# A fused deformable convolution and mixture of experts: a new order of the opening stage, tables cleared by a transfer, eight slots of inner values

**Profiler page.** One profiled execution on the slowest core, in us unless ns is written; L12 is line 12 of the kernel. 1 busy time (PEld: TensorE's weight loads), 2 busy tenths in 40 slices (PEclk: granted clock), 3 DMA queues, 4 the chain that ended last, 5 costly groups with the idle time before them and its releaser, 6 DMA issues. The chain is left out here.

```text
span 325.0 us, 8745 instructions
## 1 busy us (share of the span) xinstructions
PE 283.9 (87%) x3417; PEld 192.4 (59%) x3417; DVE 244.0 (75%) x720; ACT 256.6 (79%) x489; POOL 124.3 (38%) x127
## 2 busy tenths in 40 slices
PE   8779798858789899799999898899969999986894
PEld 3453466535458665476677665565658677765562
DVE  5979979999968989567688999355956742498365
ACT  2674978799796899987978899979858788894563
POOL 5031423502642514036366150080938625177130
PEclk9975999999999999899999999999989999997999
DMA  7310000000000000000000000000000000000000
GB/s 164 91 32 0 2 3 3 2 2 0 2 3 3 3 2 2 0 2 8 3 11 2 2 0 2 3 3 8 2 10 2 1 2 10 2 3 9 0 2 16
DMA packets 5638, 3.39 MB, mean 10 GB/s; under 512 B 5073, under 2 KB 5278, under 8 KB 5534
## 3 DMA queue, kind: packets, MB, share of 16 engines
q1 hardware_dynamic: 5598, 2.84, 3.9%
HBM read 2.04 MB, written 0.52 MB: 8 GB/s over the span
## 5 line engine op out<-in xcount | busy, mean ns | idle before, releaser
L827 DVE TENSOR_TENSOR prod<-ga_ps,wx 128x480 f32<-128x480 f32 x96 | 62.0, 651 | 43.9 <-PE ga_ps L1492 43.7
L1490 PE MATMUL ga_ps<-v_all,wk 128*128 128x80 f16 x576 | 80.1, 203 | 8.3 <-DVE prod L827 8.3
L515 POOL TENSOR_TENSOR prod<-prod 128x960 f32<-128x960 f32 (+1 forms) x20 | 38.6, 1930 | 125.2 <-DVE prod L827 125.2
L1239 ACT ACTIVATE wk<-zh_ps 128x512 f16<-128x512 f32 x108 | 65.1, 603 | 19.8 <-PE zh_ps L1456 18.5
L1492 PE MATMUL ga_ps<-v_all,wk 128*128 128x80 f16 x576 | 80.2, 203 | 0.0
L1491 PE MATMUL ga_ps<-v_all,wk 128*128 128x80 f16 x576 | 80.2, 203 | 0.0
L1490 PEld LDWEIGHTS ga_ps<-v_all,wk 128*128 128x128 f16 x576 | 57.0, 99 | 22.4 <-issue 14.9
L1244 ACT ACTIVATE wk<-zl_ps 128x512 f16<-128x512 f32 x108 | 65.0, 602 | 0.0
L1491 PEld LDWEIGHTS ga_ps<-v_all,wk 128*128 128x128 f16 x576 | 57.6, 100 | 6.0
L1492 PEld LDWEIGHTS ga_ps<-v_all,wk 128*128 128x128 f16 x576 | 57.9, 100 | 0.0
L1456 PE MATMUL zh_ps<-tab,sel_hi 128*128 128x512 f16 x108 | 41.7, 386 | 8.6 <-ACT wk L1239 7.7
(11 more groups left out here) (277 smaller groups left out, 605.5 us busy)
## 6 DMA issues: line engine op xcount, KB each, us to landing
h_all<-in_W SPq DMA_DIRECT2D x1, 512.0 KB
w_s<-in_W SPq DMA_DIRECT2D x1, 512.0 KB
x_tok<-in_x SPq DMA_DIRECT2D x1, 384.0 KB, 4.0
out_dram<-x_tok SPq DMA_DIRECT2D x6, 64.0 KB, 1.6
w_high<-w_high SPq DMA_DIRECT2D x1, 256.0 KB, 2.8
const<-in_table SPq DMA_DIRECT2D x1, 218.0 KB, 3.1
vec<-in_vectors SPq DMA_DIRECT2D x1, 132.5 KB
x_tok<-in_x SPq DMA_DIRECT2D x1, 128.0 KB, 2.3
```

Of the source, the lines that this page charges most:

```text
L515: then(pool.tensor_tensor(p[:, 0:3, :], p[:, 0:3, :], p[:, 3:6, :], ALU.add))
L827: dve.tensor_tensor(prod[q % 2][:].rearrange("p k n -> p (k n)")[:, f * PB * NV:(f + 1) * PB * NV] .rearrange("p (n c l) -> p n c l", n=PB ...
L1239: act.activation(wk[n % WR][:, 0, :], zh_ps[:], ACT.Relu, scale=W_SCALE).then_inc(s_wkh, 1)
L1490: pe.matmul(to, w_h, high, start=True, stop=False)
```

**Starting point.**

- median of three runs: 325.26 us (324.44 to 325.99)
- the profiled execution: 326.79 us, its span 325.0 us
- granted TensorE clock, mean: 0.962
- PE, DVE, ACT, POOL busy: 283.9, 244.0, 256.6, 124.3 us
- first feature transposes of TensorE (line 1445): 31.95 us after the start
- first weights of chunk 0 (line 1456): 34.66 us after the start
- column weights of chunk 0 (line 815): 37.69 us, 1.66 us long

**Computes.**

```python
def reference(x, ...):                      # x: 8 x 16 x 16 x 64, float32
    u  = layernorm(x)                       # over the 64 channels
    xp = u @ w_in + b_in                    # the image that is sampled
    x1 = gelu(layernorm(depthwise_conv3x3(u) + dw_bias) * ln_gamma + ln_beta)
    offset = x1 @ w_off + b_off             # 8 groups x 9 taps x 2 per pixel
    mask   = softmax(x1 @ w_mask + b_mask)  # over the 9 taps
    px, py = pixel + tap + offset
    samp = bilinear_gather(pad(xp), px, py) # 8 channels of a group, 9 taps
    x = x + sum_taps(samp * mask) @ w_out + b_out
    t = x.reshape(8, 256, 64)
    z = layernorm(t)
    w = two largest of softmax(z @ Wr + br), normalised
    for e in range(8):                      # ln_g, ln_b, W1, b1, W2, b2 per expert
        y[e] = gelu((z * ln_g[e] + ln_b[e]) @ W1[e] + b1[e]) @ W2[e] + b2[e]
    return t + sum_e(w[e] * y[e])
```

**Modification.**

- `HR`, the slots of `h_all`, goes from 4 to 8; the raw W1 keeps to the first part of it.
- The rows for the taps are loaded ahead of the constants, on a semaphore of their own, and TensorE's first transpose waits for them and no longer for the other weights.
- The image tables `v_all` of chunks 1 to 3 were cleared by three memsets of GpSimd. They are now cleared by one transfer that repeats a cleared tile. Three other memsets of GpSimd come right behind `conv_rstd(0)`, ahead of `input_rstd(1)`.
- The maximum and the subtraction for the taps' softmax leave `positions` and `clamps` and become `tap_logits`, which in the opening stage runs behind `products(0)`. `input_norm(1)` goes into chunk 0, and `hats(0)` ahead of `tap_weights(0)`. `selection_rows()` comes ahead of `input_stats(1)`.
- ScalarE computes the distances and the first table ahead of `tap_exp(0)`, behind a one-element Exp.
- TensorE's `bias_product` (eight matmuls) goes into chunk 0, one at a place; `image_t(0, 0)` comes ahead of `conv_t(0)`; the numbers of `keep_clock` matmuls are new, and some are bound to the distances.
- All tables of places have new numbers.

```diff
-HR = 4
+HR = 8
-PE_MIDDLE = {"input_t": 0, "convolve": [4, 6, 6.5, 7.5], "project": 5, "image_t": [9.5, 11.5], "conv_t": 13.5,
...
+PE_MIDDLE = {"input_t": 0, "convolve": [4, 6.5, 6.5, 7.5], "project": 5, "image_t": [9.5, 12], "conv_t": 13.5,
...
-POOL_MIDDLE = {"tap_tree": [15.5, 19, 22, 35.5], "combine": [33, 35.5], "conv_rstd": 16.5, "inner_rstd": 0.5,
-               "input_rstd": 31.5}
+POOL_MIDDLE = {"tap_tree": [16.5, 22.5, 25.5, 34.5], "combine": [27, 35.5], "conv_rstd": 21, "inner_rstd": 14,
+               "input_rstd": 34}
...
-FILL = [16, 10, 10, 3]
+FILL = [9, 3, 14, 9, 11, 2]
...
             sp.dma_start(x_tok[:, 0:TP, :], x_d[:, 0:TP, :]).then_inc(s_x, 16)
+            sp.dma_start(rows_in[0:K2, :], taps.rearrange("o (k c) -> (o k) c", k=K2)).then_inc(s_rows, 16)
+            sp.dma_start(rows_in[K2:K2 + 2, :], biases.rearrange("o (n c) -> (o n) c", n=2)).then_inc(s_rows, 16)
             sp.dma_start(const[:], table).then_inc(s_tab, 16)
             sp.dma_start(aff[:], affine).then_inc(s_wa, 16)
-            sp.dma_start(rows_in[0:K2, :], taps.rearrange("o (k c) -> (o k) c", k=K2)).then_inc(s_wa, 16)
-            sp.dma_start(rows_in[K2:K2 + 2, :], biases.rearrange("o (n c) -> (o n) c", n=2)).then_inc(s_wa, 16)
...
+            sp.wait_ge(s_still, 1)
+            sp.dma_start(v_all[:, 2 * VW:].rearrange("p (n r) -> p n r", r=VW // 2),
+                         still[:, 0:VW // 2].unsqueeze(1).to_broadcast([P, 2 * (B - 2), VW // 2])).then_inc(s_vz_rest, 16)
...
             conv_rstd(0)
-            input_rstd(1)
-            pool.wait_ge(s_x_rstd, 2)
-            pool.wait_ge(s_feat, 1)
+            pool.wait_ge(s_c_rstd, 1)
             pool.memset(samp_t[C:C + 1, :], 1.0)
             pool.memset(zn_high[C:NR, :], Z_SCALE)
             pool.memset(w1_low[C:NR, :].bitcast(F32), 0.0).then_inc(s_zero, 1)
             pool.wait_ge(s_zero, 3)
-            for b in range(2, B, 2):
-                ins = pool.memset(v_all[:, b * VW:(b + 2) * VW].bitcast(F32), 0.0)
-            ins.then_inc(s_vz, 1)
+            input_rstd(1)
...
+            def tap_logits(a):
+
+                logit = taps_of(a)[1]
+                link(dve.tensor_reduce(mx[:], logit, axis=AX.X, op=ALU.max))
+                for t in range(TP):
+                    ins = dve.tensor_tensor(by_tap(es)[:, t, :, :, :], logit[:, t, :, :, :].rearrange("p q g k -> p q k g"),
+                                            mx[:, t, :, :].unsqueeze(2).to_broadcast([P, Q, K2, 2]), ALU.subtract)
+                ins.then_inc(s_es, 1)
...
             conv_norm(0)
+            selection_rows()
             dve.wait_ge(s_x_rest, N_X)
             input_stats(1)
-            selection_rows()
             positions(0)
             clamps(0)
             cells(0)
             rows(0)
             fractions(0)
             products(0)
-            input_norm(1)
+            tap_logits(0)
             edges(0)
+            hats(0)
             tap_weights(0)
-            hats(0)
             column_weights(0)
...
+            act.activation(warm[:, 1:2], still[:, 0:1], ACT.Exp)
+            distances(0)
+            table_out(0, 0)
             tap_exp(0)
-            distances(0)
-            for r in range(2):
-                table_out(0, r)
+            table_out(0, 1)
...
-            keep_clock(ga_ps[0][:], FILL[2])
+            keep_clock(ga_ps[0][:], FILL[3])
             pe.wait_ge(s_ident, 2)
+            image_t(0, 0)
             conv_t(0)
-            image_t(0, 0)
             image_t(0, 1)
             pe.wait_ge(s_zero, 2)
             offsets(0)
-            bias_product()
-            keep_clock(ga_ps[0][:], FILL[3])
+            keep_clock(ga_ps[0][:], FILL[4])
+            for l in range(LOC):
+                pe.wait_ge(s_dist, l + 1)
+                keep_clock(ga_ps[0][:], FILL[5])
             for r in range(2):
                 features_t(0, r)
```

More of the change, by code:

```diff
@@ L49 @@
 ROUND = 1.5 * 2.0 ** 23
[L53 to L59, removed]
-             "outputs_out": [31.5, 31]}
@@ L61 @@
[L61 to L65, removed]
@@ L66 @@
-POOL_FIRST = {"tap_tree": [0, 12.5, 28.5, 35], "combine": [35.5, 22.5], "conv_rstd": 12, "inner_rstd": 21.5,
-              "input_rstd": 28.5}
-PE_MIDDLE = {"input_t": 0, "convolve": [4, 6, 6.5, 7.5], "project": 5, "image_t": [9.5, 11.5], "conv_t": 13.5,
-             "offsets": 15.5, "table": [30.5, 35.5], "samples_t": 3, "project_out": 4, "experts_t": 8, "router": 10.5,
+PE_FIRST = {"input_t": 3, "convolve": [7, 8.5, 9.5, 10.5], "project": 6.5, "image_t": [10, 11.5], "conv_t": 14,
+            "offsets": 15.5, "table": [24.5, 25], "samples_t": 12, "project_out": 8, "experts_t": 12.5, "router": 10,
+            "expert_in": [7.5, 15.5, 28, 42.5, 44.5, 50.5, 52.5, 67, 71, 76, 77.5, 78, 78, 81.5, 82, 92.5],
+            "expert_out": [11.5, 11.5, 13.5, 17, 19, 20.5, 23, 24], "outputs_t": [17, 25.5], "b2": 19,
+            "bias_product": [0, 0, 0, 3.5, 4.5, 4.5, 5.5, 5.5]}
@@ new lines @@
+ACT_FIRST = {"pad_image": 3.5, "project_high": 7.5, "image_out": 10.5, "conv_gelu": 14.5, "tap_exp": 19.5,
+             "distances": 22.5, "samples_out": 6, "zn_out": 17, "router_exp": 8,
+             "hidden": [4.5, 15.5, 27.5, 35, 35.5, 40, 47.5, 52, 62, 63, 65, 66.5, 66.5, 67, 67.5, 75],
+             "outputs_out": [31.5, 31]}
+DVE_FIRST = {"input_stats": 22, "input_norm": 29.5, "input_low": 1.5, "conv_stats": 10, "project_low": 8, "conv_norm": 13,
+             "image_out": 11.5, "positions": [15, 17.5, 15], "rows": [18, 18, 18, 22], "edges": 20, "hats": 23.5,
+             "tap_weights": [24, 26], "lane_sum": [9.5, 9.5, 17.5, 18.5, 28, 30, 2, 3.5], "residual": 4.5,
+             "inner_norm": 12, "zn_low": 2, "route": [4, 13, 14.5], "expert_weights": 14.5, "b2": 18.5, "bias_rows": 4.5,
+             "router_parts": 1, "w1_low": [7, 8.5, 14, 26.5], "outputs_in": [17.5, 9.5], "second_stats_": 0,
+             "second_norm": 0}
@@ L70 @@
+POOL_FIRST = {"tap_tree": [4, 14, 23, 31], "combine": [35.5, 22.5], "conv_rstd": 10, "inner_rstd": 21.5, "input_rstd": 27}
+PE_MIDDLE = {"input_t": 0, "convolve": [4, 6.5, 6.5, 7.5], "project": 5, "image_t": [9.5, 12], "conv_t": 13.5,
+             "offsets": 15.5, "table": [30.5, 35.5], "samples_t": 3, "project_out": 4, "experts_t": 8, "router": 11,
              "expert_in": [11, 13, 13.5, 14.5, 16.5, 18.5, 19.5, 21, 23, 24, 25.5, 26, 28, 29, 30, 31],
-             "expert_out": [17.5, 19, 20, 23, 27, 28, 30.5, 32.5], "outputs_t": [25.5, 35.5], "b2": 35}
@@ L72 @@
-ACT_MIDDLE = {"pad_image": 0.5, "project_high": 5.5, "image_out": 10.5, "conv_gelu": 14.5, "tap_exp": 17.5,
+             "expert_out": [17.5, 19, 20, 23, 27.5, 29.5, 30.5, 32.5], "outputs_t": [25.5, 35.5], "b2": 35}
+ACT_MIDDLE = {"pad_image": 0.5, "project_high": 6.5, "image_out": 10.5, "conv_gelu": 14.5, "tap_exp": 17,
               "distances": 20.5, "samples_out": 3.5, "zn_out": 8.5, "router_exp": 16.5,
-              "hidden": [12.5, 12.5, 14.5, 15.5, 18.5, 19.5, 19.5, 21.5, 23.5, 25, 25.5, 26.5, 28.5, 29.5, 30.5, 31.5],
+              "hidden": [12.5, 12.5, 14.5, 15.5, 18.5, 19, 19.5, 21.5, 24.5, 25, 25.5, 26.5, 28.5, 29.5, 30.5, 31.5],
@@ L75 @@
               "outputs_out": [23.5, 32.5]}
[L76 to L80, removed]
@@ L81 @@
-POOL_MIDDLE = {"tap_tree": [15.5, 19, 22, 35.5], "combine": [33, 35.5], "conv_rstd": 16.5, "inner_rstd": 0.5,
-               "input_rstd": 31.5}
+DVE_MIDDLE = {"input_stats": 1.5, "input_norm": 27, "input_low": 0.5, "conv_stats": 7.5, "project_low": 7,
+              "conv_norm": 9.5, "image_out": 10.5, "positions": [15.5, 16.5, 15.5], "rows": [18.5, 19, 19.5, 26],
+              "edges": 19.5, "hats": 21.5, "tap_weights": [28, 34], "lane_sum": [10, 13.5, 19, 19, 26.5, 27.5, 0.5, 0.5],
+              "residual": 4, "inner_norm": 4.5, "zn_low": 9, "route": [10.5, 11, 11.5], "expert_weights": 19.5, "b2": 16.5,
+              "bias_rows": 4.5, "router_parts": 12.5, "w1_low": [8, 9.5, 11, 17], "outputs_in": [23.5, 35]}
@@ L87 @@
-           "half_project_out": 50.5, "half_experts_t": 56, "half_router": 62.5}
+           "offsets": 13.5, "table": [37, 27], "samples_t": 4.5, "project_out": 5, "experts_t": 11, "router": 16.5,
+           "expert_in": [17.5, 19.5, 20, 22, 24.5, 27.5, 28.5, 29.5, 31.5, 35, 36, 36.5, 40.5, 40.5, 43.5, 46.5],
+           "expert_out": [22.5, 26, 32, 32, 44, 44, 48, 48], "outputs_t": [34.5, 53.5], "b2": 25, "half_samples_t": 49.5,
+           "half_project_out": 50.5, "half_experts_t": 57, "half_router": 61.5}
@@ L88 @@
 ACT_LAST = {"pad_image": 8, "project_high": 9, "image_out": 1.5, "conv_gelu": 24.5, "tap_exp": 23.5, "distances": 27.5,
-            "samples_out": 5, "zn_out": 11.5,
-            "hidden": [18.5, 19.5, 20.5, 22.5, 25, 27.5, 29, 30, 33.5, 35, 36, 38, 41, 42, 44, 46],
-            "outputs_out": [32.5, 48.5], "half_samples_out": 49, "half_zn_out": 55.5}
+            "samples_out": 4, "zn_out": 11,
```

(71 more changed lines are left out.)

5 lines of the change are left out of this document (1 added, 4 removed).

**After the run.** The kernel now needs 2.4% less time.

The changed kernel takes 318.04 us (median of four runs, 317.41 to 318.86), the kernel before 325.62 us in the same comparison. The ratio is 0.9758, 95% interval 0.9727 to 0.9788, so it is 2.4% faster. That is 7.9 us of 325.62 us; the medians differ by 7.6 us. The profiled execution took 318.64 us, its span is 316.9 us.

What follows compares the result with a forecast made beforehand. The opening stage's dependent chain was taken as the main bound, VectorE as chunk 0's limit, with PE, ACT and DVE taking turns later. 325.3 - 3.0 (VectorE) + 0.5 (memsets) - 2.0 (later chunks) = 320.8 us, between 316.5 and 324.8 us.

Steps and rivals of the forecast that it cites:

- The first weights of chunk 0 come 4.0 us earlier: Opening stage: four savings on the dependent chain sum to 4.0 us for the first weights, which had started at 34.66 us.
- TensorE at its full clock makes the offsets 1.7 us shorter: Opening stage: earlier image transposes and new filler keep TensorE fed, so the offset matmuls, 3.25 us before, take 1.7 us less.
- The bias product off TensorE's way gives 0.8 us: Opening stage: the 6.99 us bias product no longer holds TensorE, features follow the last product at once, about 0.8 us.
- The softmax's two operations off VectorE's way give 1.0 us: Opening stage: maximum and subtraction leave VectorE's road to the features, 0.65 us for the subtraction, together about 1.0 us.
- The rows for the taps come 0.5 us sooner: Opening stage: the rows for the taps arrive about 0.5 us sooner.
- VectorE gains 3 us in all: Opening into chunk 0: VectorE is busy 19.20 of 20 us there, so only its own earlier start counts, 3 us.
- Without the clearing beside it the second norm takes 1.0 instead of 2.29 us: Second norm, moved into chunk 0: without GpSimd's clearing beside it, about 1.0 us rather than 2.29 us.
- Three memsets beside the convolution's norm cost 0.5 us: Opening stage: GpSimd's three memsets now run beside the convolution's norm on the path and may cost it 0.5 us.
- The later chunks give 2 us through slots and places: Later chunks: eight slots and new places remove some TensorE and ScalarE waits, 2 us over three chunks, with the least certainty.

**Why the prediction was right, and where its terms were not.**

The prediction was 320.8 us, between 316.5 and 324.8 us; the kernel takes 318.04 us. The direction was right, and the time lies inside the range, 2.8 us below the forecast. There are two main causes of the gain. The new opening stage lets the four chunks begin earlier: with it alone, and old places of the later chunks and four slots behind it, the kernel takes 322.48 us, 0.9879 of before. The new places of the last chunk shorten it from 66.5 to 63.0 us: with them put back the kernel takes 321.12 us. Step by step:

**The first weights of chunk 0 come 4.0 us earlier.** They come 4.3 us earlier (30.34 instead of 34.66 us), by the terms that were forecast: 0.9 us from the rows, 1.6 us from the offsets, 0.8 us from the softmax's two operations, 0.7 us from the bias product, and 0.2 us from feature transposes at the full clock.

**TensorE at its full clock makes the offsets 1.7 us shorter.** In the profiled executions the term held: 3.25 us at a granted clock of 0.50 became 1.70 us at 1.00 (1.2 and 2.4 GHz). It is on the way of VectorE, which had waited 1.56 us for the offsets and now doesn't wait. The reason given, the order of the transposes, failed: with that order put back the offsets took 1.73 us behind a wait of 2.02 us, and the kernel 318.44 us. Before, the clock had fallen behind a wait of 1.81 us. Nor does the program alone decide it: of two kernels with the same instructions up to there, one had a clock of 1.00 and offsets of 1.70 us, the other 0.50 and 3.16 us. The offsets ran at the full clock in seven of the nine profiled kernels with the new opening or parts of it, so that the profiled execution shows this term in full is partly luck. The mean granted clock was 0.949 to 0.972 in all 27 executions of the kernel before that ran beside the experiments, and 0.981 to 1.000 in the four of the changed kernel, so the change as a whole keeps the clock up more; which part of it does stays open. The page "TensorE: Matmul & The Clock Gate" of the Trainium skill (What's actually happening) says that the point of transition varies with the phase in which a kernel starts; the two equal openings at 1.00 and 0.50 agree with it without showing it.

**The bias product off TensorE's way gives 0.8 us.** It gave 0.7 us to the first weights, as the features now follow the last product after 0.06 us instead of 0.77 us, and nothing to the kernel. With the bias product between offsets and features again, and the old filler numbers and order of transposes around it, it took 5.53 us and the first weights came 1.4 us later, but the kernel took 317.85 us. Earlier weights help only until VectorE has its column weights, and those set the start of the weighing. The product is also not gone: in chunk 0 its first six matmuls stand between the first and the second weights, where ScalarE waits 1.83 us.

**The softmax's two operations off VectorE's way give 1.0 us.** Half right. They delay the features by 0.8 us, but they must run ahead of the column weights in either order, so on VectorE itself they move nothing that counts. With them and the second norm back at their old places the first weighing came 1.0 us later, by waits of VectorE for ScalarE's exponential (0.44 us) and for the first gathers (0.58 us), as the features were 1.9 us late; 1.0 us of this was filler at a clock of 0.74. How much of it is theirs was not separated, and the time of the kernel (319.48 us, ratio 0.9769) doesn't settle it.

**The rows for the taps come 0.5 us sooner.** It was 0.9 us: the copy of the transposed rows starts at 6.60 instead of 7.50 us.

**VectorE gains 3 us in all.** It gained 5.1 us up to its column weights (37.69 to 32.60 us) and 4.7 us up to the first weighing (40.53 to 35.78 us). The parts of the 5.1 us, read from the two timelines: 0.9 us from the rows; 1.6 us from the offsets, since the positions start 2.6 us earlier in all; 0.9 us from the norm, which moved behind the column weights and so returns ahead of the first weighing; and 1.7 us from operations that GpSimd's memsets no longer stretch, 1.3 us in `edge_a` (1.55 to 0.30 us) and 0.4 us in one of 128x32 (0.63 to 0.18 us). But chunk 1 starts only 2.8 us earlier, and 4.0 us where the clock stayed at 1.00 in chunk 0. So the 3 us came out nearly right for what reaches the end, but not by the reason given, that VectorE is the limit of chunk 0: it now waits for TensorE's gathers there, 4.3 us instead of 1.0 us from 35 to 88 us.

**Without the clearing beside it the second norm takes 1.0 instead of 2.29 us.** It took 0.98 us, but the clearing had not run beside it. The norm ran from 31.10 to 33.39 us and three small memsets of GpSimd from 31.30 to 33.33 us, the clearing from 33.40 us on. Moving those three ahead freed the norm and `edge_a`; of the 1.7 us only 0.4 us fell in the clearing. In the new order the clearing would hit more: with it back on GpSimd, `edge_a`, a one-source float32 operation from and to SBUF, took 1.89 instead of 0.30 us, ending with the memsets.

**Three memsets beside the convolution's norm cost 0.5 us.** This did not happen: the first memset starts at 16.67 us, and the norm beside it takes 1.10 us as before. It reads PSUM. The Trainium skill, "SBUF — State Buffer" (Who interferes with whom), says that GpSimd and VectorE share a port pair under an exclusive lock, which VectorE needs in its two-port modes. The traces agree with that rule in both places: the norm from PSUM and the subtraction from PSUM (0.65 us beside the memsets) are not held up, `edge_a` is. That `edge_a` runs in such a mode is suggested by its 0.30 us, where operations of its size with two sources take 0.45 us, and not shown.

**The later chunks give 2 us through slots and places.** This was the term most undersized. By the traces chunks 1 and 2 give 1.1 and 0.5 us, the last chunk 3.5 us and the rest 0.2 us, 5.3 us in all. With the last chunk's places and the tail put back the last chunk takes 66.1 us instead of 63.0 us, and VectorE's waits for the gathers in it 17.8 us instead of 13.3 us. The eight slots alone give nothing (321.12 us with eight, 321.44 us with four, on the old last places), but the new places could not run with four. By ratios the shares are 1.2% for the opening stage with the places of chunk 0 (0.9879), about 0.5% for the middle places, with the slots and the place of the subtraction among them (0.9879 to 0.983), and 0.7% for the last ones (0.983 to 0.9758), with intervals of 0.3 to 0.6% to either side of each ratio. Which of the moved pieces of the last chunk does it was not tried.

**What to carry to other kernels.**

When a chain of several engines sets the start of a loop, find the engine whose first product in the loop comes last, and count only what shortens its own way; a matmul taken off another engine's way can show 1.4 us earlier work and no time at all. Work that is moved into the loop counts there: chunk 0 lasted 57.9 us at full clock and 57.6 us before. Before blaming one memset for a stretched operation, lay both timelines side by side, as here three small ones did what the large one was blamed for. Clear buffers by a transfer rather than by GpSimd where VectorE runs float32 operations from SBUF at that moment. Before moving an operation that looks like mere bookkeeping, look for who waits on the buffer it reads: a softmax's maximum and subtraction, the latter 1.8 us later in chunk 2, cost 4.7 us over the kernel, and TensorE's waits for the PSUM bank they read rose from 1.1 to 4.5 us.

**What the runs showed of the hardware.**

- The TensorE clock fell to 0.50 at about 20 us in the profiled executions of three kernels, the one before (behind a wait of TensorE of 1.81 us), the one that clears by GpSimd and the one with the old last places and four slots (0.34 us both). It stayed at 1.00 in others behind waits of 0.34 and 2.02 us, one of them with the same instructions up to there as the one with four slots. The length of the last wait does not decide it.
- A fall of the clock cost nothing from 20 to 40 us in one execution (0.68 and 0.64 there, chunk 1 at 88.4 us, the whole 317.37 us), where TensorE had slack. In another, at 0.52 and 0.50 from 40 to 50 us, TensorE was never free and VectorE worked 4.0 of 10 us.
- One transfer from a repeated tile cleared 1440 KB of SBUF:

```profile
v_all<-still SPq DMA_DIRECT2D x1, 1440.0 KB, 9.8
```

It took 9.8 us from issue to landing, beside the loads of the weights, and only one wait on a load is new, 0.47 us of ScalarE at 12.9 us; the three memsets of GpSimd took 2.90 us before, of which 0.4 us showed on VectorE, and 2.58 us in the new order, where they cost it 1.6 us.
